# Normalisation on ScalarE and a joined value step in a one-core transformer block

**Profile.** How to read it: one execution, slowest core, us unless ns; L and a number is a source line. 1 busy time by engine, 2 the same in 40 slices (tenths; PEclk the granted TensorE clock), 3 DMA queues, 4 the chain that set the end, 5 groups by cost and what they waited for, 6 DMA issues and landing times.

```text
span 240.1 us, 6204 instructions
## 1 busy us (share of the span) xinstructions
PE 195.0 (81%) x2090; PEld 107.9 (45%) x2093; DVE 187.4 (78%) x794; ACT 136.2 (57%) x271; POOL 87.8 (37%) x174
## 2 busy tenths in 40 slices
PE   7975797657768789568789999898899978989793
PEld 2731322334434355335443554465445535545393
DVE  3658989848987868999879969989998962275775
ACT  8126046637758786748586656778664767641200
POOL 0000308622534892345259933423533452220000
PEclk9999999979999999999999999999999997699998
DMA  5939993856000384700504962005000000600011
GB/s 150 205 89 313 247 133 131 138 158 104 5 0 7 131 130 151 123 0 5 177 3 166 213 129 26 3 14 211 2 4 0 4 1 5 220 4 0 0 46 44
DMA packets 16655, 20.98 MB, mean 87 GB/s; under 512 B 1880, under 2 KB 13552, under 8 KB 16112
## 3 DMA queue, kind: packets, MB, share of 16 engines
q1 hardware_dynamic: 16624, 20.59, 35.6%
HBM read 13.08 MB, written 7.36 MB: 85 GB/s over the span
## 4 chain that ended last, share of the span: by engine, by line
PE 49%; DVE 20%; issue 11%; ACT 10%; DMA 5%; SPq 2%; POOL 1%; DVEq 0%
PE v_bank L695 11%; DVE scored L1006 9%; PE e_bank L541 7%; PE side L530 6%; PE b_bank L656 6%; ACT probs L837 6%; PE a_bank L646 3%; DVE normed L948 3%; DMA q_stack<-maxT 2%; PE side L566 2%; PE side L589 2%; PE side L594 2%; DMA wmod_sb<-wmod 2%; DVE maxima L1006 1%; DVE stats L901 1%
## 5 line engine op out<-in xcount | busy, mean ns | idle before, releaser
L1006 DVE CUSTOM_DVE_ANT_0 scored<-a_bank,causal_sb 128x512 bf16<-128x512 f32 (+3 forms) x256 | 111.6, 486 | 18.5 <-PE a_bank L646 17.8
L837 ACT ACTIVATE probs<-b_bank 128x512 f32<-128x512 f32 x178 | 85.1, 522 | 32.1 <-PE b_bank L656 30.5
L656 PE MATMUL b_bank<-q_stack,k_stack 63*128 63x128 bf16 (+2 forms) x414 | 54.3, 244 | 21.6 <-ACT probs L837 9.7
L492 POOL TENSOR_SCALAR_AFFINE_SELECT probs<-probs 128x512 f32<-128x512 f32 x64 | 40.3, 655 | 64.8 <-ACT probs L837 64.8
L646 PE MATMUL a_bank<-k_stack,q_stack 54*128 54x512 bf16 (+3 forms) x256 | 58.0, 305 | 4.6 <-DVE maxima L1006 3.4
L656 PEld LDWEIGHTS b_bank<-q_stack,k_stack 63*128 63x128 bf16 (+1 forms) x414 | 24.6, 94 | 56.6 <-ACT probs L837 35.8
L695 PE MATMUL v_bank<-probs,v_aug 128*32 128x128 f32 (+2 forms) x896 | 46.0, 331 | 0.0
L695 PEld LDWEIGHTS v_bank<-probs,v_aug 128*32 128x32 f32 x896 | 23.3, 111 | 18.1 <-issue 11.7
L541 PE MATMUL e_bank<-masked,ew_sb 128*128 128x512 f32 x48 | 25.0, 617 | 0.0
L646 PEld LDWEIGHTS a_bank<-k_stack,q_stack 54*128 54x128 bf16 x256 | 18.4, 94 | 11.2 <-DVE maxima L1006 6.7
L1006 DVE DVE_READ_ACCUMULATOR2_ANT maxima<- 128x1 f32 x256 | 21.0, 82 | 0.0
(11 more groups left out here) (130 smaller groups left out, 246.3 us busy)
## 6 DMA issues: line engine op xcount, KB each, us to landing
parts_scratch<-parts SPq DMA_DIRECT2D x8, 384.0 KB, 2.5
chosen<-onehot_scratch SPq DMA_DIRECT2D x3, 1024.0 KB, 4.7
q_stack<-parts_scratch SPq DMA_DIRECT2D x6, 384.0 KB, 6.1
k_stack<-parts_scratch SPq DMA_DIRECT2D x6, 384.0 KB, 6.2
parts_scratch<-parts SPq DMA_DIRECT2D x8, 256.0 KB, 2.8
parts_scratch<-parts SPq DMA_DIRECT2D x8, 128.0 KB, 2.8
q_stack<-maxT SPq DMA_DIRECT2D x64, 2.0 KB
out<-result SPq DMA_DIRECT2D x3, 256.0 KB, 4.0
```

Of the source, the lines that this page charges most:

```text
L492: nc.gpsimd.affine_select(out=diag, in_=diag, compare_op=ALU.is_ge, fill=0.0, base=0, pattern=[[0, TT], [1, 128]], channel_multiplier=-1)\
L656: return nc.tensor.matmul(bank_of_b(6 * g + 2 * k + h)[:, at:at + cols], k_stack[b % 2][lo:hi, k0:k0 + 128], q_stack[b % 2][lo:hi, q0:q0 + ...
L837: nc.scalar.activation(probs[:, u % 2, 2 * (g % 2) + par, P_AT[k]:P_AT[k] + WIDTH[k]], bank_of_b(n)[:, 0:WIDTH[k]], ACT.Exp).then_inc(b_em ...
L1006: last = nc.vector.tensor_tensor_reduce(out=scored[:, n % 4, at:at + keys], in0=a_bank[n % AB][:, at:at + keys], in1=causal_sb[:, T - keys:T],
```

**Old kernel.**

| | before |
|---|---|
| time, median of 3 (range) | 238.12 us (237.89 to 240.56) |
| profiled execution: time, span | 241.87 us, 240.1 us |
| PE busy | 195.0 us (81%) |
| DVE busy | 187.4 us (78%) |
| ACT busy | 136.2 us (57%) |
| POOL busy | 87.8 us (37%) |
| granted TensorE clock, mean | 0.975 |
| chain that ended last | PE 49%, DVE 20%, issue 11%, ACT 10%, DMA 5% |

**Computes.**

```python
mod = (_silu(c) @ wmod).reshape(4, 6, 1, -1)          # sa, ca, ga, sb, cb, gb
h = _layernorm(x) * (1 + ca) + sa
x = x + ga * attention(h, Wq, Wk, Wv, Wo)             # causal softmax, 16 heads of 8 features
h = _layernorm(x) * (1 + cb) + sb
chosen = argmax(h @ gate_w.T)                         # one of 8 experts for each row
x = x + gb * (h + (h @ expert_w[chosen].T))
```

**Change tried.** The six normalisations between the first and the last move from VectorE (subtract the mean, multiply by the root) to ScalarE (scale and shift, in four instructions per norm); GpSimd computes the shift, minus mean times root. The statistics of batch 1 come ahead of the first query and key, its load is issued earlier, and the modulation weights are loaded before the identity. Four idle fills ahead of the first norm and two of the three behind it go. The value products of two pairs take two steps of 512 and 768 columns where they took 512, 384 and 384, and the heads are turned back one place sooner. The gate of the first three batches uses e_bank in place of side, with its choice on VectorE at a place of its own. One expert's mask goes from VectorE to GpSimd, experts are fed in other places, some by twos, and the second half of the parts of a batch is stored and fetched later.

```diff
-    FILL_START, FILL_NORM, FILL_AFTER, FILL_PLACE, FILL_TASK = 10, 4, {"norm1": 3, "key": 2}, 2, 1
+    FILL_START, FILL_NORM, FILL_AFTER, FILL_PLACE, FILL_TASK = 10, 0, {"norm1": 1, "key": 2}, 2, 1
...
-    SIDE = {(0, 0): [("norm2", 2)], (0, 2): [("gate", 2)], (1, 2): [("norm1", -1)], (2, 0): [("expert_back", 3)],
-            (2, 2): [("query", -1)], (3, 2): [("key", -1)], (5, 0): [("value", -1)], (5, 2): [("attn", 1)],
+    SIDE = {(0, 0): [("norm2", 2)], (1, 1): [("expert_back", 3)], (1, 2): [("norm1", -1)],
+            (2, 2): [("query", -1)], (3, 2): [("key", -1)], (5, 1): [("value", -1)], (5, 2): [("attn", 1)],
             (6, 0): [("outproj", 1)]}
...
-    FEED = {(4, 0): 0, (4, 1): 1, (4, 2): 2, (5, 1): 3, (5, 2): 4, (6, 2): 5, (7, 0): 6, (7, 1): 7}
-    MASK_DVE = {(3, 0): [0], (3, 2): [2], (4, 0): [3], (4, 2): [4], (5, 0): [5]}
-    MASK_POOL = {(3, 0): [1], (5, 0): [6], (6, 0): [7]}
...
+    GATE, ONEHOT, CHOSEN = (0, 2), (1, 0), (1, 2)
+    LATER = {"norm1": (2, 0), "key": (4, 0)}
+    FEED = {(4, 0): [0], (4, 2): [1, 2], (5, 0): [3], (6, 2): [4, 5], (7, 0): [6], (7, 1): [7]}
+    MASK_DVE = {(3, 0): [0], (3, 2): [2], (4, 0): [3], (4, 2): [4]}
+    MASK_POOL = {(3, 0): [1], (5, 0): [5, 6], (6, 0): [7]}
...
-    N1_STATS, N1_ROOT, N1_END = (7, 0), (0, 0), (1, 0)
-    N2_STATS, N2_ROOT, N2_END = (6, 1), (6, 2), (7, 2)
-    STORE, FETCH = {(3, 2): 0, (4, 2): 1}, {(4, 0): 0, (5, 0): 1}
+    N1_STATS, N1_ROOT, N1_END = (7, 0), (0, 0), (1, 1)
+    N2_STATS, N2_ROOT, N2_END = (6, 1), (6, 2), (7, 1)
+    STORE, FETCH = {(3, 2): 0, (5, 0): 1}, {(4, 0): 0, (6, 2): 1}
...
-    VALUES = [[(0, 1, 384, 512), (2, 3, 128, 896)], [(1, 2, 256, 1024), (0, 0, 128, 0)],
-              [(1, 1, 128, 128), (2, 2, 128, 256), (3, 3, 128, 384)]]
+    VALUES = [[(0, 1, 384, 512), (2, 3, 128, 896)],
+              [(1, 2, 256, 1024), (0, 0, 128, 0), (1, 1, 128, 128), (2, 2, 128, 256), (3, 3, 128, 384)]]
...
-        return (u, late // 2) if 0 <= u < NP // 2 and late % 2 == 0 else None
+        return (u, late // 2) if 0 <= u < NP // 2 and late in (0, 2) else None
...
-        if (g - LAG) % 2 == 1 and k == 1 and 0 <= (g - LAG - 3) // 2 < NP // 2:
+        if (g - LAG) % 2 == 1 and k == 0 and 0 <= (g - LAG - 3) // 2 < NP // 2:
             found.append(("heads_back", (g - LAG - 3) // 2))
...
@@ sync
             sp.dma_start(c_sb[:, :], cT).then_inc(loaded_c, 16)
+            sp.dma_start(wmod_sb[:, :], wmod).then_inc(loaded_mod, 16)
             sp.dma_start(ident_sb[:, :], ident).then_inc(loaded_ident, 16)
-            sp.dma_start(wmod_sb[:, :], wmod).then_inc(loaded_mod, 16)
             for dst, src in ((wq_sb[:, :], wqT), (wk_sb[:, :], wkT), (wv_sb[:, :], wvT)):
                 sp.dma_start(dst, src).then_inc(loaded_attn, 16)
+            sp.dma_start(x_sb[:, 1, :, :], x[1].rearrange("(t p) d -> p t d", p=128)).then_inc(loaded_x1, 16)
             sp.dma_start(place_sb[:, :, :, :, :], place).then_inc(loaded_place, 16)
...
             sp.dma_start(identb_sb[:, :], identb).then_inc(loaded_identb, 16)
-            sp.dma_start(x_sb[:, 1, :, :], x[1].rearrange("(t p) d -> p t d", p=128)).then_inc(loaded_x1, 16)
...
@@ gpsimd, newton_steps
+                nc.gpsimd.tensor_scalar(minus_mean[:, :], meanvar[:, :, 0], -1.0, None, ALU.mult)
...
+                nc.gpsimd.tensor_tensor(shift[:, :], minus_mean[:, :], rstd[:, :], ALU.mult).then_inc(rstd_ready, 1)
...
@@ tensor
+                if batch_at(GATE, g, k, -2, B - 1) is not None:
+                    n = g // 8 - 2
...
+                    if n >= 1:
+                        pe.wait_ge(e_emptied, n)
+                    pe.wait_ge(loaded_w, LOADED_W)
+                    pe.wait_ge(side_by_act, by_act("norm2", n))
+                    gate(e_bank, n).then_inc(gate_filled, 1)
...
-                if feed(g, k):
-                    b, e = feed(g, k)
+                for b, e in feeds(g, k):
                     feed_expert(e, b)
...
@@ scalar
+            def normalise(n, src):
+
+                act.wait_ge(rstd_ready, n)
+
+                act.wait_ge(side_filled, USE[NORMS[n - 1]] + 1)
+                for t in range(TT):
+                    last = nc.scalar.activation(normed[:, t, :], src[:, t, :], ACT.Identity, bias=shift[:, t:t + 1],
+                                                scale=rstd[:, t:t + 1])
+                last.then_inc(norm_done, 1)
...
                 for name, n in tasks(g, k):
-                    task(name, n)
+                    if name not in LATER or n == 0:
+                        task(name, n)
+                for name, place in LATER.items():
+                    if batch_at(place, g, k, 1) is not None:
+                        task(name, g // 8 + 1)
+                for place, name, ahead, last in ((N1_END, "norm1", 1, B), (N2_END, "norm2", -1, B - 1)):
+                    if batch_at(place, g, k, ahead, last) is not None:
+                        b = g // 8 + ahead
+                        normalise(NORMS.index((name, b)), x_sb[:, b, :, :] if name == "norm1" else x1[:, b % 2, :, :])
...
@@ vector
+            dve.wait_ge(loaded_x1, 16)
+            begin_stats(x_sb[:, 1, :, :])
+            begin_root(1)
...
             for s, name in ((0, "query"), (1, "key")):
...
-                if (g, k) == (0, 0):
-                    dve.wait_ge(loaded_x1, 16)
-                    begin_stats(x_sb[:, 1, :, :])
...
-                if batch_at(N1_END, g, k, 1) is not None:
-                    b = g // 8 + 1
-                    end_norm(NORMS.index(("norm1", b)), x_sb[:, b, :, :])
-                if batch_at(N2_END, g, k, -1, B - 1) is not None:
-                    b = g // 8 - 1
-                    end_norm(NORMS.index(("norm2", b)), x1[:, b % 2, :, :])
+                if batch_at(GATE, g, k, -2, B - 1) is not None:
+                    dve.wait_ge(gate_filled, g // 8 - 1)
+                    choose(g // 8 - 2)
```

More of the change, by code:

```diff
@@ L75, in adaln_block @@
     P_AT = [0, 512, 1024]
-    SIDE = {(0, 0): [("norm2", 2)], (0, 2): [("gate", 2)], (1, 2): [("norm1", -1)], (2, 0): [("expert_back", 3)],
-            (2, 2): [("query", -1)], (3, 2): [("key", -1)], (5, 0): [("value", -1)], (5, 2): [("attn", 1)],
+    SIDE = {(0, 0): [("norm2", 2)], (1, 1): [("expert_back", 3)], (1, 2): [("norm1", -1)],
+            (2, 2): [("query", -1)], (3, 2): [("key", -1)], (5, 1): [("value", -1)], (5, 2): [("attn", 1)],
             (6, 0): [("outproj", 1)]}
-    SIDE_LAST = {(8 * B, 0): [("norm2", B - 2)], (8 * B, 2): [("gate", B - 2)], (8 * B + 2, 0): [("expert_back", B - 3)],
+    SIDE_LAST = {(8 * B, 0): [("norm2", B - 2)], (8 * B + 2, 0): [("expert_back", B - 3)],
                  (8 * B + 2, 2): [("ew_rows", 0)], (8 * B + 5, 2): [("attn", B - 1)],
@@ L85, in adaln_block @@
                  (8 * B + 8, 1): [("gate", B - 1)]}
-    ONEHOT, CHOSEN = (1, 0), (1, 2)
-    FEED = {(4, 0): 0, (4, 1): 1, (4, 2): 2, (5, 1): 3, (5, 2): 4, (6, 2): 5, (7, 0): 6, (7, 1): 7}
-    MASK_DVE = {(3, 0): [0], (3, 2): [2], (4, 0): [3], (4, 2): [4], (5, 0): [5]}
-    MASK_POOL = {(3, 0): [1], (5, 0): [6], (6, 0): [7]}
-    FEED_LAST = {(4, 0): 0, (5, 1): 1, (5, 2): 2, (6, 1): 3, (6, 2): 4, (7, 0): 5, (7, 1): 6, (7, 2): 7}
+    GATE, ONEHOT, CHOSEN = (0, 2), (1, 0), (1, 2)
[3 more added lines that the diff above has]
+    MASK_POOL = {(3, 0): [1], (5, 0): [5, 6], (6, 0): [7]}
+    FEED_LAST = {(4, 0): [0], (5, 1): [1], (5, 2): [2], (6, 1): [3], (6, 2): [4], (7, 0): [5], (7, 1): [6], (7, 2): [7]}
     MASK_LAST = {(3, 1): range(0, 4), (4, 0): range(4, 8)}
@@ L113, in value_step, with batch_at @@
         u, late = divmod(3 * (g - LAG - 1) + k - 2, 6)
-        return (u, late // 2) if 0 <= u < NP // 2 and late % 2 == 0 else None
-    def batch_at(place, g, k, ahead, last=B):
+        return (u, late // 2) if 0 <= u < NP // 2 and late in (0, 2) else None
+    def batch_at(place, g, k, ahead, last=B, first=0):
         b = g // 8 + ahead
-        return b if (g % 8, k) == place and g >= 0 and 0 <= b < last else None
+        return b if (g % 8, k) == place and g >= 0 and first <= b < last else None
     def masks(g, k, pool):
@@ L128, in masks, with feeds, root_at @@
         return [(b, e) for e in (MASK_POOL if pool else MASK_DVE).get((g % 8, k), [])]
-    def feed(g, k, early=0):
-        g, k = divmod(3 * g + k + early, 3)
+    def feeds(g, k):
         b = g // 8 - 2
-        e = (FEED_LAST if b == B - 2 else FEED).get((g % 8, k))
-        return (b, e) if e is not None and 0 <= b < B - 1 else None
+        if g < 0 or not 0 <= b < B - 1:
+            return []
+        return [(b, e) for e in (FEED_LAST if b == B - 2 else FEED).get((g % 8, k), [])]
+    def root_at(g, k):
+        n1, n2 = batch_at(N1_ROOT, g, k, 1, B, 2), batch_at(N2_ROOT, g, k, -1, B - 1)
+        return ("norm1", n1) if n1 is not None else ("norm2", n2) if n2 is not None else None
     def tasks(g, k):
@@ L171, in by_act @@
         return emptied(USE[name, n] + 1)[1]
[L174 to L181, removed]
```

(55 more changed lines are left out.)

**Outcome.** Run time went up by 7.8%.

The changed kernel is slower: 257.82 us (median of 4, 256.35 to 260.18) against 239.34 us for the kernel before on the same chip, a ratio of 1.078 with a 95% interval of 1.066 to 1.090. The profiled execution took 256.35 us, its span is 254.6 us.

What follows compares the result with a forecast made beforehand. Three engines were taken to set the pace in turn, after a serial start. From 238.1 us, 3.5 for the start and 3.5 for the middle came off and 0.5 for the joined step went back: 231.6 us, between 226.5 and 238.

Steps and rivals of the forecast that it cites:

- The joined value step: TensorE's value products: joining only shifts TensorE's work; the longer burst may starve VectorE for a moment, 0.5 us back.
- the longer burst: TensorE's joined value step: some 1.6 us where there were two of 0.8, put at 0.5 us back.
- sixteen bursts: Slower case: TensorE waits about 1 us for each of six norms and sixteen bursts in part.
- its case for a slower time: ScalarE, held by normalisations and joined bursts, empties score banks late; TensorE waits, ending at 243 us; chance of slower 0.09.
- VectorE's relief: Middle: six normalisations, 9.8 us, and two masks leave VectorE; about half counts where VectorE fills its stage, 3.5 us off.
- The start: Serial chain before the first scores: fills go, batch 1's statistics and normalisation leave the chain; 3.5 us off.
- ScalarE as the strongest rival: ScalarE, emptying two score banks, is held by normalisations and joined bursts; time ends at 243 us; chance of slower 0.09.
- The joined bursts: TensorE's joined value steps, named beside the normalisations as holding ScalarE in the slower case of 243 us.

**Why the prediction was wrong.**

The forecast was 231.6 us, faster by 2.7%, and the kernel took 257.82 us, slower by 7.8%.

**The main cause was in the diff and had no term in the sum.** The changed tables fetch a batch's key rows four places before the next batch begins, where it was nine, and now behind four transfers of maxima. The prediction did not price that entry at all. The transfers land 5 to 7 us after their issue, too late for the batch's first score: at each of the three borders TensorE began 0.2 us behind the landing, having stood still for 10.4 us in all. With that one table entry put back the kernel took 247.6 us, 10.2 less, and 9.3 us of the waits were gone. Putting the late fetch alone into the kernel before made it 254.3 us, a ratio of 1.052 to the kernel before.

**The joined value step was mis-sized, and the heads' sooner place had no term.** The prediction said that joining two value steps only shifts TensorE's work, and put 0.5 us on the longer burst, which "may starve VectorE for a moment". Of the heads that are turned back one place sooner it said nothing. With the fetch early, going back to three steps and the heads' old place took the kernel from 247.6 to 239.8 us. So the two together cost 7.8 us where 0.5 was forecast. One moment was priced, but the joined run comes 16 times, once for every two groups; the prediction counted sixteen bursts only in its case for a slower time. The engines pass scores through two and three banks, and TensorE's waits for those banks were 21.0 us with the change and 13.2 without. By the traces 4.5 us of that difference are waits for VectorE, at places where the turned-back heads now stand between two blocks of scores, and 3.3 are waits for ScalarE. No run separates the two, the run of 1.44 us on TensorE and the heads' place, so how they share the 7.8 us stays open. With ScalarE's copy of the finished value bank moved one place later, and the rest as joined, the kernel took 245.6 us, so that copy is a small part at most.

**VectorE's relief was real and did not show in the time.** The prediction counted half of the saved work where VectorE had most of a stage busy, 3.5 us. With fetch and value steps as before and every other part of the change kept, VectorE was busy 177.6 us in place of 187.4, and idle ahead of its score instructions 29.6 us in place of 18.5: 9.8 us of relief stand against 11.1 us more of waiting for TensorE. The rows of these instructions on the two pages, before and in that kernel:

```profile
L1006 DVE CUSTOM_DVE_ANT_0 scored<-a_bank,causal_sb 128x512 bf16<-128x512 f32 (+3 forms) x256 | 111.6, 486 | 18.5 <-PE a_bank L646 17.8
```

```profile
L1041 DVE CUSTOM_DVE_ANT_0 scored<-a_bank,causal_sb 128x512 bf16<-128x512 f32 (+3 forms) x256 | 111.5, 487 | 29.6 <-PE a_bank L652 29.2
```

That kernel took 0.998 of the time before (0.992 to 1.003). VectorE's busy share in a 21 us stretch, 19.90 us of it, was read as its limit there; with less to do VectorE waited for the scores instead. That the relief is worth nothing is not shown: in the changed kernel, moving the six normalisations back to VectorE gave 262.0 us against 257.8, so it may have saved some 4 us that other moves (the gate, the masks, the feeds) took back. No run separates these.

**The start was right in size.** 3.5 us were forecast and 3.2 gained at the first row maxima. With fetch and value steps as before the lead is 2.7 us at that point, 2.6 at the ninth of 16 blocks of row maxima, and gone at the thirteenth; the start, too, was given back in the kernel's later half. Why is open. A low clock is not the answer, for the granted clock is 1.00 from 107.4 to 236 us there.

**ScalarE as the strongest rival was the wrong rival.** The prediction held ScalarE's new instructions to be the way in which the time could end slower, at 243 us. Its price was right: 0.48 us per instruction, below the 0.6 taken as a bound. But it held nothing up: with the six normalisations back on VectorE and all else as changed the kernel took 262.0 us, no less than the changed kernel. The joined bursts, named in the same sentence, belong to the second cause above.

The two causes account for the whole loss: 257.8 us, 247.6 with the fetch early, 239.8 with three steps and the heads' old place too, and the kernel before at 239 to 241 us beside each. The 7 us of gain that the prediction took off for the start and for VectorE are not in the last of these either.

**What to carry to other kernels.**

In a diff of schedule tables, price each moved transfer first: its issue, what stands ahead of it on its queue, its measured time to landing, and the first instruction that needs it. A move that leaves less slack than the landing time costs its wait at every repetition: here 10.4 us at three borders.

With two or three banks between the engines, look at what each engine does between two hand-overs of a bank, not only at the sum of its work. Here one run of 1.44 us on TensorE in place of two of some 0.8, and small instructions of VectorE moved next to its statistics and masks, cost 7.8 us together while TensorE's busy time changed by 1.3 us (199.4 and 198.1). And a wait that the chain calls "issue" just behind an engine's new work need not come from that work: look for a landing at the same time before blaming it.

**What the runs showed of the hardware that was not expected.**

A product on VectorE and one on GpSimd, both of two tiles in SBUF, stood in each other's way. In the changed kernel with only the late fetch undone (timeline: start us, us, engine, line, operation):

```profile
123.81 1.16 POOL L478 TENSOR_TENSOR rest<-proj,parts 128x512 f32<-128x512 f32 x1
125.04 1.49 POOL L479 TENSOR_TENSOR parts<-rest,parts 128x512 bf16<-128x512 f32 x1
```

```profile
123.87 1.64 DVE L1112 TENSOR_TENSOR masked<-h2T,chosen 128x512 f32<-128x512 f32 x1
```

VectorE's mask takes 0.68 us as a rule (median of 16) and 1.64 here: it began 0.06 us after GpSimd's instruction of 1.16 us, and the extra 0.96 us is nearly the rest of that one. The next one on GpSimd is longer in turn, 1.49 in place of 1.16. The Trainium skill, "SBUF — State Buffer", section "SBUF: two separate sides", describes the port pair that the two engines share as "an exclusive lock, not a bandwidth split"; this row agrees. TensorE's next scores start at 126.34 us, after a stop of 1.72 us behind this mask. No run measured what the collisions cost in all.
